# A two-layer transformer on one core: the second batch's mlp of layer 0 and its head of layer 1 worked in halves of the tokens, with the order of all engines planned anew

### What does this kernel compute?

```python
# one layer; B = 2, T = 512, C = 144, H = 16
mod = silu(c) @ W_ada + b_ada          # six parts: shift, scale, gate for attention and for the mlp
h = layernorm(x) * (1 + scale_msa) + shift_msa
q, k, v = split(h @ W_qkv + b_qkv)
o = softmax(q @ k.T / sqrt(9) [+ causal mask in layer 1]) @ v
x = x + gate_msa * (o @ W_proj + b_proj)
h = layernorm(x) * (1 + scale_mlp) + shift_mlp
x = x + gate_mlp * (act(h @ W1 + b1) @ W2 + b2)
```

### Which lines change?

The set `HALVES` names what is worked in two parts of 256 tokens: the tail of layer 0's batch 1 `(0, 1, 1)`, the head of layer 1's batch 1 `(1, 1, 0)`, and, as before, the last tail `(1, 1, 1)`. In the tail of layer 0's batch 1, `aT`, `stats`, `norm`, `hT`, `fc1`, `tanh` and `gate` become two items each of half the width; `proj` and `fc2` are as they were but wait only for their own half. In the head, `stats`, `norm` and `hT` become two items each; `qk` for tiles 0 and 1 waits only for the first half. `then_head` puts the head's first-half items among the tail's last `fc2` items. `pv` waits for the half of V that it reads instead of for both. The waits of other items that name the last part are adapted. The planner's numbers `HOLD`, `CALM`, `HASTE` and `READING` get other values, so all lists of instructions are made anew.

```diff
+HALVES = {(0, 1, 1), (1, 1, 0), (1, 1, 1)}
+
+def parts(l, b, k):
+    return (1, 2) if (l, b, k) in HALVES else (0,)
+
+def part_with(l, b, k, t):
+    return 1 + t // (NT // 2) if (l, b, k) in HALVES else 0
+
+def norm_items(l, b, k, s):
+    return [("stats", l, b, k, s), ("norm", l, b, k, s), ("hT", l, b, k, 1, s), ("hT", l, b, k, 0, s)]
...
 def head_items(l, b):
+    after = ([("split", l, b, 0)] if (l, b) == (0, 0) else []) + [("v", l, b, i) for i in range(2)]
+    qk = [("qk", l, b, t) for t in range(NT)]
+    if len(parts(l, b, 0)) == 1:
+        return norm_items(l, b, 0, 0) + qk + after
+    one, two = norm_items(l, b, 0, 1), norm_items(l, b, 0, 2)
+    return one[:1] + two[:1] + one[1:2] + two[1:2] + one[2:] + qk[:2] + two[2:] + qk[2:] + after
...
+def then_head(tail, head):
+    l, b = tail[0][1:3]
+    if len(parts(l + 1, b, 0)) == 1:
+        return tail + head
+    outs = tail[-NT:]
+    return tail[:-NT] + outs[:2] + head[:1] + outs[2:3] + head[2:3] + outs[3:] + head[1:2] + head[3:]
...
-HOLD = {'attend': 4, 'max': 5, 'shift': 2}
-OTHERS, CALM = 3, 5
-HASTE = {'head': (0, -21000, 1000, 9000), 'tail': (0, 0, -3000, 0), 'gather': (-5000, 0, 1000, 0), 'shift': (0, -3000, 0, 0)}
+HOLD = {'attend': 5, 'max': 5, 'shift': 2}
+OTHERS, CALM = 3, 4
+HASTE = {'head': (0, -21000, 0, 0), 'tail': (0, 20000, 0, 0), 'gather': (-5000, -7000, 0, -1000), 'shift': (0, 0, -3000, 0)}
...
-READING = {'weights': 60000, 'side': 60000, 'strips': 20000, 'shift': 60000, 'gather': 300000}
+READING = {'weights': 60000, 'side': 300000, 'strips': 20000, 'shift': 0, 'gather': 20000}
...
-                    if kt == 0 and g % NG == 0:
-                        for i in range(2):
-                            released(pe, ("v", l, b, i))
+                    if kt % 2 == 0 and g % NG == 0:
+                        released(pe, ("v", l, b, kt // 2))
...
                     for c in range(NF):
-                        pe.wait_ge(g_ready, GATE[("gate", l, b, c, part_with(l, b, t // 2))])
+                        pe.wait_ge(g_ready, GATE[("gate", l, b, c, part_with(l, b, 1, t))])
```

More of the change, by code:

```diff
@@ L163, in steps @@
             after = {"acol": [], "agate": [],
-                     "v": [("ACT", ("hT", l, b, 0, 0, 0))],
-                     "proj": [*(("ACT", ("aT", l, b, r, part_with(l, b, rest[-1]))) for r in range(2)), ("POOL", ("agate", l, b))],
-                     "fc2": [("DVE", ("gate", l, b, NF - 1, part_with(l, b, rest[-1] // 2)))]}[kind]
+                     "v": [("ACT", ("hT", l, b, 0, 0, part_with(l, b, 0, 2 * rest[-1])))],
+                     "proj": [*(("ACT", ("aT", l, b, r, part_with(l, b, 1, 2 * rest[-1]))) for r in range(2)), ("POOL", ("agate", l, b))],
+                     "fc2": [("DVE", ("gate", l, b, NF - 1, part_with(l, b, 1, rest[-1])))]}[kind]
             add(stream, "PE", item, cost[kind][0], *after, loaded.get(item, 0))
@@ L186, in steps @@
             if norm and norm != item[:4]:
-                after += [("PE", ("hT", *norm[1:], r, 0)) for r in range(2)]
+                after += [("PE", ("hT", *norm[1:], r, parts(*norm[1:])[-1])) for r in range(2)]
             norm = item[:4]
@@ L194, in steps @@
             if rows and rows != item[1:4]:
-                before = [("DVE", ("hT", *rows, 0, 0)) if rows[2] else ("PE", ("v", *rows[:2], 1))]
+                before = [("DVE", ("hT", *rows, 0, parts(*rows)[-1])) if rows[2] else ("PE", ("v", *rows[:2], 1))]
             if r == 0 and s != 1:
@@ L201, in steps @@
         elif kind == "qk":
-            add("side", "PE", item, 970, ("ACT", ("hT", l, b, 0, 0, 0)), loaded.get(item, 0))
+            add("side", "PE", item, 970, ("ACT", ("hT", l, b, 0, 0, part_with(l, b, 0, rest[-1]))), loaded.get(item, 0))
             add("side", "ACT", item, 310, ("PE", item), *([("PE", ("sT", (b + 1) * NG - 1))] if l else []))
@@ L212, in steps @@
             c = rest[1]
-            mlp = ([("DVE", ("gate", *((l, 0) if b else (l - 1, 1)), c, 0))] if l or b else
+            old = (l, 0) if b else (l - 1, 1)
+            mlp = ([("DVE", ("gate", *old, c, parts(*old, 1)[-1]))] if l or b else
                    [("POOL", ("wsplit", 1, 1)), ("PE", ("agate", 1, B - 1))])
@@ L224, in steps @@
         for b in range(B):
-            parts = range(1, 2) if (l, b) == (0, 0) else range(2)
-            for p in parts:
+            thirds = range(1, 2) if (l, b) == (0, 0) else range(2)
+            for p in thirds:
                 add("split", "POOL", ("split", l, b, p), 6450 if p else 3050, ("DVE", ("qk", l, b, NT - 1)))
@@ L675, in rows_used @@
             if k0:
[L676 removed]
+                eng.wait_ge(split, HTN[("hT", l0, b0, 1, 0, parts(l0, b0, 1)[-1])])
             else:
@@ L983, in _ @@
                     full(act, item)
-                    last_use = ("gate", *before(l, b), c, 0)
+                    last_use = ("gate", *before(l, b), c, parts(*before(l, b), 1)[-1])
                     if last_use in GATE:
                         act.wait_ge(g_ready, GATE[last_use])
-                    if (l, b, c) == (0, 0, 0):
+                    if (l, b, c) == (0, 0, 0) and s < 2:
                         act.wait_ge(low_w[1], 1)
```

19 lines of the change are left out of this document (7 added, 12 removed).

### What did one profiled run look like?

How to read it: one execution, slowest core, us unless ns; L and a number is a source line. 1 busy time by engine, 2 the same in 40 slices (tenths; PEclk the granted TensorE clock), 3 DMA queues, 4 the chain that set the end, 5 groups by cost and what they waited for, 6 DMA issues and landing times.

```text
span 297.3 us, 6288 instructions
## 1 busy us (share of the span) xinstructions
PE 273.2 (92%) x2359; PEld 153.9 (52%) x2365; DVE 209.6 (71%) x390; ACT 190.9 (64%) x301; POOL 101.9 (34%) x212
## 2 busy tenths in 40 slices
PE   8998998999999889889999876989899998999986
PEld 3686752333327425244457652747545454537676
DVE  7478989767679998958116988695745769631483
ACT  2263447977895688956973669184677767982261
POOL 6859780088000200102038203143943333322100
PEclk9997759999999999999999999999999999999999
DMA  5740000000000000000000000000000000000001
GB/s 144 217 126 0 2 0 0 3 0 2 0 2 0 2 0 0 3 1 2 0 2 0 2 0 2 0 3 4 0 2 2 0 2 0 2 1 22 20 3 40
DMA packets 5585, 4.58 MB, mean 15 GB/s; under 512 B 762, under 2 KB 5121, under 8 KB 5556
## 3 DMA queue, kind: packets, MB, share of 16 engines
q1 hardware_dynamic: 5556, 4.18, 5.1%
HBM read 3.59 MB, written 0.59 MB: 14 GB/s over the span
## 4 chain that ended last, share of the span: by engine, by line
PE 65%; ACT 12%; DVE 11%; issue 7%; POOL 3%; POOLq 0%; DVEq 0%; ACTq 0%
PE OB L1351 13%; PE banks L1302 7%; PE banks L1391 7%; DVE negm L1136 6%; PE banks L1329 6%; ACT probs L964 6%; PE banks L1285 6%; PE banks L1257 3%; PE banks L1258 2%; PE banks L1248 2%; PE banks L1187 2%; ACT xh L997 2%; PE banks L1358 2%; PE banks L1212 2%; PE banks L1228 2%
## 5 line engine op out<-in xcount | busy, mean ns | idle before, releaser
L1136 DVE TENSOR_REDUCE negm<-banks 128x2 f32<-128x1024 f32 (+2 forms) x112 | 125.0, 1142 | 27.8 <-PE banks L1302 13.7
L964 ACT ACTIVATE probs<-banks 128x1024 f32<-128x1024 f32 (+1 forms) x112 | 104.2, 973 | 30.4 <-PE banks L1329 26.7
L1351 PE MATMUL OB<-probs,V 128*10 128x512 f32 (+3 forms) x512 | 55.5, 515 | 1.9 <-POOL probs L877 1.8
L1302 PE MATMUL banks<-KS,QS 54*128 54x512 bf16 (+3 forms) x256 | 42.0, 355 | 6.0 <-DVE negm L1136 2.8
L1329 PE MATMUL banks<-QS,KS 56*128 56x512 bf16 (+3 forms) x256 | 39.1, 344 | 5.1 <-DVE negm L1136 2.4
L877 POOL TENSOR_SCALAR_AFFINE_SELECT probs<-probs 128x512 f32<-128x512 f32 x32 | 20.9, 660 | 44.2 <-ACT probs L964 44.2
L1285 PE MATMUL banks<-identb,rowsT 128*128 128x128 bf16 x384 | 29.2, 227 | 2.8 <-POOL rowsT L869 1.6
L868 POOL CAST rowsT<-negm 128x16 bf16<-128x16 f32 x16 | 5.4, 338 | 76.1 <-DVE negm L1136 76.0
L1285 PEld LDWEIGHTS banks<-identb,rowsT 128*128 128x128 bf16 x384 | 23.4, 101 | 15.2 <-issue 11.1
L1329 PEld LDWEIGHTS banks<-QS,KS 56*128 56x128 bf16 x256 | 10.9, 93 | 35.3 <-issue 11.8
L1302 PEld LDWEIGHTS banks<-KS,QS 54*128 54x128 bf16 x256 | 11.4, 94 | 28.5 <-issue 10.8
(11 more groups left out here) (128 smaller groups left out, 439.2 us busy)
## 6 DMA issues: line engine op xcount, KB each, us to landing
X<-in_x SPq DMA_DIRECT2D x2, 288.0 KB, 3.5
out<-X SPq DMA_DIRECT2D x8, 72.0 KB, 1.6
xh<-in_L_cond_W_ada SPq DMA_DIRECT2D x2, 216.0 KB
xh<-in_L_cond_Wa SPq DMA_DIRECT2D x1, 432.0 KB
at<-in_L_cond_W_fc SPq DMA_DIRECT2D x1, 288.0 KB
xh<-in_L_cond_W SPq DMA_DIRECT2D x1, 288.0 KB
w_fc<-in_L_cond_W_fc SPq DMA_DIRECT2D x1, 288.0 KB
w_fc<-in_L_cond_W SPq DMA_DIRECT2D x1, 288.0 KB
```

Source lines behind the costliest of these rows:

```text
L964: nc.scalar.activation(e, s, ACT.Exp, scale=SCALE).then_inc(bank_free[BANK[item]], 1)
L1136: nc.vector.tensor_reduce(m, s, AX.X, ALU.max, negate=True).then_inc(bank_free[BANK[item]], 1)
L1302: ins = nc.tensor.matmul(o[:, i * w:(i + 1) * w], QS[b][rows, h // 2 + pair, qt * P:(qt + 1) * P], KS[b][rows, h // 2 + pair, 0:w], start= ...
L1351: ins = nc.tensor.matmul(OB[CT * j:CT * j + VW, q0:T], V[b][:, kt, h + j, :], probs[:, kt % 2, j, q0:T], start=(kt == 0), stop=(kt == NT - 1))
```

### How fast was the old version?

| | us |
|---|---|
| median of 3 runs | 298.11 |
| the runs | 298.11, 298.11, 299.01 |
| the profiled execution's own time | 299.01 |
| its span, first to last instruction | 297.3 |
| PE / DVE / ACT / POOL busy in the span | 273.2 / 209.6 / 190.9 / 101.9 |
| mean granted clock of TensorE | 0.977 |

### Did it help?

New time over old: 0.9855, so faster.

Median 294.1 us (293.86 to 294.91) against 298.56 us (298.11 to 299.06) of the kernel before on the same chip: ratio 0.9855, 95% interval 0.9826 to 0.9884, 4.46 us less. The forecast was 294.8 us, that is 3.3 us less between executions that are otherwise alike. The profiled execution took 294.09 us, its span 292.4.

A forecast was written before the change was run, and what follows sets the result against it. No engine is full from 160 to 200 us; a chain of short dependent side steps starves others. Gains 0.9 + 3.2 + 1.0, loss 1.8: 299.0 - 3.3 = 295.7 us profiled, 294.8 as median, range 293 to 297.

The forecast's parts named there:

- (g): New order over the whole span from the planner's new numbers: taken as 0, bounds -2.5 and +2.5 us.
- (a): First fc1 after the split of hT: the first half can start earlier, gain 0.9 us, bounds 0 and 2.75.
- (b): Block of 40 fc2 products: in halves, ScalarE's 6.45 us wait falls to about half, gain 3.2 us, bounds 0 and 6.4.
- (c): Head of layer 1's batch 1: last half some 2.8 us sooner after fc2, gain taken 1.0 us, bounds 0 and 4.
- (d): Added half-width instructions: VectorE 3.6 us more, ScalarE 1.9 hidden; loss 1.8 us, bounds 0 and 3.6.
- (e): Weight loads of half-width products: hidden at 0.12 us per product, so nothing added to the sum.
- Rival 5: 190 ns weight loads pace the 40 half products: +2.9 us on the forecast, 297.7 us; chance 0.03.
- (f): Edits to pv's wait, HOLD and CALM: no price, nothing won from pv's wait; CALM 0 to 0.3 us.
- Rival 1: Slower: VectorE bounds the stretch replacing 160 to 200 us, from about 37 busy of 40; 298.8 to 301.5 us; slower 0.32.
- Rival 2: No change: groups after 210 us keep 10.3 us each because TensorE sets that; 298.1 us; chance 0.11.
- Rival 3: More than forecast: ScalarE's idle 15.5 us in 160 to 200 goes to scores; 290.6 us; 0.18 shared with the clock's better side.
- Rival 4: Clock: new order of the opening changes its low stretch, 2 us either way, 292.8 or 296.8; better side within a shared 0.18.

The follow-up runs named there:

- halves_only: Kernel after with the planner's numbers HOLD, CALM, HASTE and READING of before; median 297.2 us, ratio 0.9989.
- whole_best: Kernel after with only the last tail in halves, as before, and planner's numbers searched longer for that shape; median 293.81 us, ratio 0.9835.
- mlp_searched: Kernel after with the head of layer 1's batch 1 whole and planner's numbers searched for that shape; median 295.51 us, ratio 0.9899.
- params_only: Kernel before with the planner's new numbers and no new halves; median 303.21 us, ratio 1.018.
- halves_best: Kernel after, halves kept, with planner's numbers searched as long as those of whole_best; median 294.5 us, ratio 0.9881.
- fc2_waits_both: Kernel after with the same lists, but every fc2 of layer 0's batch 1 waits for both halves' gates; median 297.73 us, ratio 0.9982.
- Whole_searched: Kernel after with only the last tail in halves, as before, and planner's numbers searched for that shape; median 294.73 us, ratio 0.9869.
- after_again: Kernel after unchanged, measured once more; median 293.97 us, ratio 0.9869.
- mlp_only: Kernel after with the head of layer 1's batch 1 whole again, after's numbers kept; median 298.53 us, ratio 1.0015.
- gather_old: Kernel after with only the gather entry of HASTE set back to before's values; median 299.86 us, ratio 1.0045.

### Why was the prediction right, and where it was not?

The time was: 294.1 against 294.8, and at equal clock 3.2 us less against 3.3. The attribution inside that sum holds only in part, and that the number came out so close is in part luck, as (g) shows.

**(a) First fc1.** Forecast 1.9 us after the start of the split, gain 0.9. The first product of before (its timeline), for the split that began at 171.66:

```profile
174.51 0.47 PE L1195 MATMUL banks<-hT_p,w_fc 128*128 128x512 f32 x1 [0.42 <-issue]
```

Measured 2.23 (169.93 to 172.16) against 2.85: gain 0.6, mis-sized by 0.3. The other four steps of the split took what they took in the earlier trace rows; only the last, L1125, took 0.74 instead of 0.42. GpSimd's L906 was running when it started (timeline of after), and in halves_only, where GpSimd was idle then, the same step took 0.43 and the first product came 1.91 us after the start of the split (169.55 to 171.46), as forecast:

```profile
171.08 0.70 POOL L906 TENSOR_SCALAR_AFFINE_SELECT probs<-probs 128x512 f32<-128x512 f32 x1 [2.65 <-ACT probs L993]
```

```profile
170.94 0.43 DVE L1125 TENSOR_TENSOR hT_p<-hT,hT_p 128x256 fp32r<-128x256 f32 x1
...
171.46 0.36 PE L1224 MATMUL banks<-hT_p,w_fc 128*128 128x256 f32 x1
```

So the forecast of (a) holds for a split that has GpSimd out of its way, and the term left that meeting out.

**(b) The block.** Two blocks of 20, ScalarE's wait 3.18, both as forecast, and 2.9 us when the wait for both halves is put back, against 3.2, or 4.2 with the clock's fall behind TensorE's pause, which the step did not have. But the step took for granted that what is taken off the wait is won at the end. In halves_only the wait is down to 2.51 us and the kernel is only 0.9 us faster than before, and whole_best pays 5.66 us there and ends 1 to 2 us earlier than after. The test "no wait above 3.5 us" failed in another place, for the new order put layer 0 batch 0's fc2 in one block of 40, where before it stood in two (timeline of after):

```profile
127.85 5.18 PE L1419 MATMUL banks<-g_fc,U 128*128 128x144 f32 x40
...
133.42 1.02 ACT L993 ACTIVATE probs<-banks 128x1024 f32<-128x1024 f32 x1 [4.55 <-PE banks L1358]
```

**(c) The head.** First qk after 34.8 us, under the 40 forecast. Of the 9 us that it is earlier, 0.55 show in groups 9 to 15 (60.97 against 61.52). If these are the head's, they lie within the bounds of 0 to 4 and are half of the 1.0 taken; no run separates them from the new order. Mlp_searched, with the head whole, is level with after, which agrees with a small worth of the head's halves.

**(d) Added instructions.** Summed by groups, VectorE got about 3.2 us (gate products 1.3, split 1.4, stats 0.5), forecast 3.6; its busy time rose by only 0.6. Other groups fell by some 0.9 (the products with rstd, L1105, by 0.5), and records that overlap count once in the busy time. ScalarE rose by 2.7, forecast about 2. These two lines (groups; after) stand for the gate products, 22.5 us, where before's L1181 and L1172 have 14.3 and 6.9:

```profile
L1210 DVE SCALAR_TENSOR_TENSOR U<-U,xh 128x256 f32<-128x256 f32 (+3 forms) x30 | 15.1, 512 | 4.2 <-ACT xh L1026 3.3
L1201 DVE SCALAR_TENSOR_TENSOR U<-U,xh 128x256 f32<-128x256 f32 (+3 forms) x15 | 7.4, 504 | 1.1 <-ACT xh L1026 1.0
```

How much of it is on the path no run tells; the 1.8 taken is neither shown nor refuted.

**(e) Loads.** Half chunks follow one another by 0.48 us (174.36 to 174.84) among other work too, four products and four loads of 190 ns: 0.12 each, as forecast. Rival 5 fell. The rule in the Trainium skill, "TensorE: Matmul & The Clock Gate", Part 3, "The mechanism", that loads overlap only into another row group is contradicted here a second time. The same section also names the background weight buffer as a target that lets a load run ahead; the prediction left this out, and the 0.12 us agree with it.

**(f) Edits without a price.** Right, and more than that: with the old HOLD and CALM, and without pv's new dependency in the steps, the lists of after are the same to the item.

**(g) The new order elsewhere.** This is the step that failed. It was priced at 0, within 2.5. Measured: the new numbers alone cost between 1.1 us (at an equal mean clock) and 6.0 (from group 0's end on); one entry of them, set back, is +4.4 or more; group 7 comes 2.7 us later after group 0, which is what the prediction named as making it wrong (in absolute time it moved by only 0.8, the clock hid the rest); and numbers fitted to the old structure win as much as the whole change. The halves with the old numbers are worth 0.9 us, not 3.3. The sum came out right because the halves' gain, 5.1 - 1.8, was argued as if an order that uses them came with it. Such an order did, in the numbers that (g) took for neutral, and that its worth filled the gap so closely is luck.

**The rivals.** Rival 1 fell: VectorE is busy 35.47 of 40, under the 37 from which it was to decide, and the 20 us of urgency which it rested on change no list, in after or in params_only. Rival 2 had a true half: groups 9 to 15 kept their pace in after (60.97 against 61.52), but 61 us are no limit that TensorE sets, since three orders ran them in 57.8 us. Rival 3 gave 290.6; of ScalarE's idle 15.5 us in the stretch, 11.5 are left. Rival 4, the clock, did come about at its better side, 1.9 of the 2 us priced, but by another cause: not a new order of the opening, whose lists are the same, but from one execution to the next. By medians it is 1.3 us. The prediction also named a changed low stretch as a sign of being wrong, and it did change, 0.74 to 0.86; that sign couldn't judge the change, as the same program moves it.

**What stays open.** Why the low stretch of the opening has a different length in executions of one program; no run varied what could set it. How much the halves are worth to a fitted order at the full clock, since halves_best lost its clock in the mlp. And why the value of gather decides so much: which product placed later lets group 8 end 8.9 us sooner was not traced.

### What carries over to other kernels?

Where a program lays out the order, a change of structure and the numbers behind the order are one change: price them together, and before a gain is put down to the structure, give the old structure numbers of its own (here that alone came to a ratio of 0.9835, where the change has 0.9855, 0.9869 and 0.9894 in its three measurements, with intervals that overlap). A wait taken off the busiest-looking place is worth what the rest of the order hangs on it: putting it back cost after 2.9 us or more, while another order kept the wait and was faster. Compare executions at an equal mean clock where the low stretch lies in the same place, and measure stages from an event behind it.

The Trainium skill, "Perfetto Trace Analysis", section "Optimizing Scalar/DVE Operations", says that breaking up instructions may finish work sooner where ScalarE and VectorE aren't saturated but cause gaps on other engines; halves_only agrees weakly, with 0.9 us, and whole_best is faster without the split.

### What was not expected of the hardware?

- The mean granted clock of one and the same program ranged over 0.966 to 0.988, and its time over 297.0 to 301.4 us (before; 0.977 to 0.988 and 293.6 to 296.2 in after), in steps with that clock.
- Pauses of TensorE of 1.27 and 0.35 us at fc2, in fc2_waits_both, were followed by a granted clock of 0.83 over 180 to 190 us, where after, without them, has 1.00. Whole_searched has 0.83 there too, behind pauses of 0.56, 0.59 and 1.47 us; before, with 0.46, 1.08 and 0.77, and whole_best, with 0.56, 0.59 and 0.86, kept 1.00.
- In halves_best the clock was 0.66 over 170 to 180 us with TensorE recorded busy 9.24 of 10, in a stretch of half-width products. TensorE's pauses ahead of it, from 168 to 172 us, were 0.53, 0.23 and 0.46 us; after, with 0.39, 0.23 and 0.42 in the same place, kept 1.00.
- VectorE's L1125, which reads two tensors in on-chip memory, takes longer when GpSimd's L906 is running as it starts. In half width it took 0.74 to 0.75 us so in after, after_again, mlp_only, mlp_searched, fc2_waits_both and halves_best, and 0.43 in halves_only and gather_old, where GpSimd was idle; in full width 1.00 (after, at 245.51 us) instead of 0.69. Where L1125 started first, in whole_best at 170.97, it kept its 0.69, and L906 took 0.92, against a mean of 0.64 in after.
